# A four-layer graph network on one core: inverse degree scaled behind the product, GpSimd makes round 0's f16 parts, round 0's first two products in other PSUM banks

**Profiler page.** The page is one execution under the profiler, slowest core; times in us unless marked ns, Lnnn a source line. Parts: engine busy times, 40 slices in busy tenths (PEclk is TensorE's granted clock), DMA queues, the critical chain, the costliest instruction groups (busy, mean ns, idle before and its releaser), DMA issues.

```text
span 1074.9 us, 24651 instructions
## 1 busy us (share of the span) xinstructions
PE 1002.1 (93%) x10246; PEld 596.3 (55%) x10246; DVE 521.0 (48%) x1025; ACT 275.7 (26%) x561; POOL 90.0 (8%) x108
## 2 busy tenths in 40 slices
PE   0479999999999999999999999999999999999997
PEld 0367777777546556444465444564445644447454
DVE  7899999975422344211242332242233434345434
ACT  0889999995200000100000000000000001112100
POOL 4610000002131200000000000000000000000100
PEclk9999999999999999999999999999999999999999
DMA  8338778879898847887669786598765997745951
GB/s 254 83 100 342 322 323 345 328 323 375 259 363 338 319 183 287 334 330 265 233 244 418 284 312 244 194 409 335 299 243 207 355 387 267 300 154 210 417 207 34
DMA packets 60044, 301.61 MB, mean 281 GB/s; under 512 B 10634, under 2 KB 14620, under 8 KB 56413
## 3 DMA queue, kind: packets, MB, share of 16 engines
q1 hardware_dynamic: 56650, 291.26, 70.7%
q0 software_dynamic: 3344, 9.67, 2.8%
HBM read 238.05 MB, written 62.87 MB: 280 GB/s over the span
## 4 chain that ended last, share of the span: by engine, by line
PE 87%; DVE 3%; issue 3%; ACT 3%; POOL 1%; DMA 1%; ACTq 0%; DVEq 0%; SPq 0%
PE ps L1598 49%; PE ps L1591 19%; PE ps L1693 6%; PE ps L1720 6%; PE ps L1510 2%; PE ps L1554 2%; PE ps L1541 2%; POOL arena L573 1%; ACT arena L1272 1%; ACT arena L1271 1%; DVE arena L805 1%; DMA edge_table<-arena 1%; DMA arena<-in_edge_w 0%; PE ps L1449 0%; DVE arena L801 0%
## 5 line engine op out<-in xcount | busy, mean ns | idle before, releaser
L1598 PE MATMUL ps<-arena 125*128 125x500 f32 (+2 forms) x700 | 267.8, 537 | 0.0
L1598 PE MATMUL ps<-arena,parts_even 125*128 125x500 f32 (+2 forms) x700 | 267.5, 537 | 0.0
L1598 PEld LDWEIGHTS ps<-arena,parts_even 125*128 125x128 f32 x700 | 130.5, 188 | 125.8 <-issue 111.3
L1598 PEld LDWEIGHTS ps<-arena 125*128 125x128 f32 x700 | 130.3, 188 | 124.9 <-issue 110.4
L965 DVE TENSOR_TENSOR arena<-ps,arena 128x500 f32<-128x500 f32 (+2 forms) x28 | 17.4, 623 | 296.9 <-PE ps L1598 296.9
L1356 ACT ACTIVATE arena<-arena,bcol 128x500 f32<-128x500 f32 (+2 forms) x28 | 18.7, 667 | 482.4 <-DVE arena L968 482.4
L1591 PE MATMUL ps<-arena 125*128 125x500 f16 (+3 forms) x700 | 137.7, 352 | 1.0 <-DVE arena L965 0.9
L1271 ACT ACTIVATE arena<-ps 128x450 f16<-128x450 f32 (+1 forms) x187 | 116.2, 621 | 9.9 <-PE ps L1720 9.9
L1720 PE MATMUL ps<-arena 64*128 64x52 f16 (+1 forms) x6300 | 97.3, 176 | 18.5 <-ACT arena L1272 14.4
L801 DVE TENSOR_TENSOR arena<-arena 128x5376 f16<-128x5376 f16 (+1 forms) x38 | 110.8, 2914 | 0.0
L1272 ACT ACTIVATE arena<-ps 128x450 f32<-128x450 f32 (+1 forms) x187 | 109.5, 586 | 0.0
(11 more groups left out here) (190 smaller groups left out, 731.9 us busy)
## 6 DMA issues: line engine op xcount, KB each, us to landing
arena<-weight_mats SPq DMA_DIRECT2D x20, 3250.0 KB, 11.6
arena<-weight_mats SPq DMA_DIRECT2D x20, 3000.0 KB, 10.1
arena<-count_mats SPq DMA_DIRECT2D x15, 3125.0 KB, 17.6
weight_mats<-arena SPq DMA_DIRECT2D x25, 1562.5 KB, 8.0
count_mats<-arena SPq DMA_DIRECT2D x25, 781.2 KB, 3.9
arena<-weight_mats SPq DMA_DIRECT2D x4, 2437.5 KB, 8.7
arena<-weight_mats SPq DMA_DIRECT2D x4, 2250.0 KB, 8.2
arena<-count_mats SPq DMA_DIRECT2D x3, 2343.8 KB, 13.0
```

Of the source, the lines that this page charges most:

```text
L1598: ins = t.matmul(o, xs[:, k, :], rhs, start=(k == 0), stop=(k == NC - 1))
```

**Old kernel.**

| what | us |
|---|---|
| median of three runs | 1078.72 |
| profiled execution | 1076.68 |
| span of the profile | 1074.9 |
| TensorE busy | 1002.1 (93%) |
| VectorE busy | 521.0 (48%) |
| ScalarE busy | 275.7 (26%) |
| GpSimd busy | 90.0 (8%) |
| mean granted TensorE clock | 0.993 |

**Task.**

```python
def mean_agg(x, src, dst, n):
    s = segment_sum(x[src], dst, num_segments=n)
    deg = segment_sum(ones(src.shape[0]), dst, num_segments=n)
    return s / maximum(deg, 1.0)[:, None]

# layer 0
agg = segment_sum(x[src], dst);  h = x + agg
x = layernorm(x + x @ Wres + bres + maximum(h @ W1 + b1, 0) @ W2 + b2)
# layer 1: twice
h = features + mean_agg(features, src, dst, n)
h = relu((h @ Wa.T + ba) @ Wb.T + bb)
# layer 2: four steps with normalised edge weights and tanh
# layer 3: sum over edges of (x @ W + b + edge features @ We + be), relu
```

**Change tried.** Three edits in the path that this input takes.

- The inverse degree is no longer a row that scales the aggregate's columns. VectorE's `mean` (PSUM times `inv_deg`) goes, and ScalarE copies the sum to `T1` unscaled. The scaling is done in `layer_1` by one multiply-add for each chunk in place of one add for each group. The store of `inv_row` and its broadcast loads go.
- Round 0's f16 parts (a cast and a subtraction for each group) move from VectorE's `rest_0` to GpSimd's `split_rows`, placed among the own entries; the first own addition follows the fourth split.
- Round 0's `product1` of groups 0 and 1 write banks 6 and 7 in place of 2 and 3, and are issued ahead of the waits for the last copies of the build. The ring's later loads wait for the end of the last sum, not for its copy.

```diff
+        def first_bank(q, general):
+            return 6 + q if q < 2 and not general else 2 + q % 2
...
-                sp.wait_ge(deg_ok, 1)
-                sp.dma_start(inv_row.rearrange("c t -> t c"), inv_n[:, :],
-                             allow_slow_non_contiguous=True).then_inc(inv_out, 16)
...
-                sp.wait_ge(inv_out, 16)
-                row = inv_row.rearrange("c t -> (c t)").rearrange("(o n) -> o n", o=1)
...
-                sp.wait_ge(sum0_out, PAIRS + 1)
+                sp.wait_ge(agg0_done, PAIRS + 2)
...
+                def split_rows(g):
+                    cs = slice(GROUP_AT[g], GROUP_AT[g + 1])
+                    pool.wait_ge(v_ready, g + 1)
+                    nc.gpsimd.tensor_copy(parts(1)[:, 0, cs, :], Xn[:, cs, :]).then_inc(high_ok, 1)
+                    pool.wait_ge(high_ok, g + 1)
+                    nc.gpsimd.tensor_tensor(parts(1)[:, 1, cs, :], Xn[:, cs, :], parts(1)[:, 0, cs, :],
+                                            ALU.subtract).then_inc(parts_ready, 1)
...
+                make_own(0, 1, 0)
+                for g in range(4):
+                    split_rows(g)
+                add_own(0, 1, 0)
+                make_own(1, 1, 1)
+                split_rows(4)
+                split_rows(5)
+                add_own(1, 1, 1)
+                split_rows(6)
...
-                v.tensor_tensor(y, bank(4 + i, n), bias(r + 1, n), ALU.add).then_inc(s2_read, 1)
+                    for c in range(n):
+                        ins = v.scalar_tensor_tensor(y[:, c, :], bank(4 + i, n)[:, c, :], inv_n[:, GROUP_AT[g] + c:GROUP_AT[g] + c + 1],
+                                                     brow[0:NP, r + 1, :], ALU.mult, ALU.add)
+                    ins.then_inc(s2_read, 1)
...
                     moments_0(g)
-                    if g:
-                        rest_0(g - 1)
                     scales_0(g)
-                rest_0(GROUPS - 1)
+                dve.wait_ge(parts_ready, GROUPS)
                 for q in range(GROUPS, 3 * GROUPS):
-                    mean(q)
...
+                    if not general and r in (1, 2, 7):
+                        act.wait_ge(item_used, item_no[(r, g, 0)] + 1)
+                        act.wait_ge(s2_done, q - 1)
+                        s.activation(T1[i][:, 0:n * NP], ps[:, i, 0:n * NP], ACT.Copy).then_inc(sum_taken, 1)
...
+                pe.wait_ge(sum0_out, PAIRS)
+                product1(0)
+                product1(1)
                 pe.wait_ge(counts_out, UNITS * PAIRS)
                 pe.wait_ge(weights_out, UNITS * PAIRS + OUT_PAD)
-                pe.wait_ge(sum0_out, PAIRS)
-                product1(0)
                 for g in range(1, GROUPS):
-                    if g < GROUPS - 1:
+                    if 1 < g < GROUPS - 1:
                         product1(g)
```

More of the change, by code:

```diff
@@ L115, in build_program @@
         weight_mats = nc.dram_tensor("weight_mats", (PAIRS, 2, 128, NC * NP), F32).ap()
-        inv_row = nc.dram_tensor("inv_row", (NC, NP), F32).ap()
         dinv_row = nc.dram_tensor("dinv_row", (NC, NP), F32).ap()
@@ L320, in build_program @@
         fold_ps = sem("fold_ps")
-        inv_out = sem("inv_out")
-        inv_in = sem("inv_in")
         dinv_ok = sem("dinv_ok")
@@ L329, in build_program @@
         squares_ok = sem("squares_ok")
+        high_ok = sem("high_ok")
         own_ok = sem("own_ok")
@@ L624, in ones, with make_own @@
                     return ident16[0:NP, 0:NP].unsqueeze(1).to_broadcast([NP, n, NP])
[L626 to L629, removed]
+                def make_own(j, r, g):
                     n = chunks_of(g)
@@ L633, in fast, with add_own @@
                                             .to_broadcast([NP, n, NP]), ALU.mult).then_inc(own_ok, 1)
+                def add_own(j, r, g):
                     block = own_of(r, g)
                     pool.wait_ge(own_ok, j + 1)
-                    nc.gpsimd.tensor_tensor(block, block, more, ALU.add).then_inc(own_in, 1)
+                    nc.gpsimd.tensor_tensor(block, block, own_block[j % 2][:, 0:chunks_of(g), :], ALU.add).then_inc(own_in, 1)
+                def split_rows(g):
[5 more added lines that the diff above has]
+                                            ALU.subtract).then_inc(parts_ready, 1)
+                for c in range(3):
+                    gather(c)
+                pool.wait_ge(deg_ok, 1)
+                make_own(0, 1, 0)
[7 more added lines that the diff above has]
+                split_rows(6)
+                for j, (r, g) in enumerate((r, g) for r in (1, 2) for g in range(GROUPS)):
+                    if j >= 2:
+                        make_own(j, r, g)
+                        add_own(j, r, g)
                 for c in range(3, NC):
@@ L879, in layer_1 @@
                 dve.wait_ge(s2_done, q + 1)
-                v.tensor_tensor(y, bank(4 + i, n), bias(r + 1, n), ALU.add).then_inc(s2_read, 1)
+                if general:
+                    v.tensor_tensor(y, bank(4 + i, n), bias(r + 1, n), ALU.add).then_inc(s2_read, 1)
+                else:
+                    for c in range(n):
+                        ins = v.scalar_tensor_tensor(y[:, c, :], bank(4 + i, n)[:, c, :], inv_n[:, GROUP_AT[g] + c:GROUP_AT[g] + c + 1],
+                                                     brow[0:NP, r + 1, :], ALU.mult, ALU.add)
+                    ins.then_inc(s2_read, 1)
                 dve.wait_ge(s2_read, q + 1)
@@ L945, in finish @@
                     layer_3(q, True)
[L947 to L955, removed]
             def convolve(q):
@@ L1011, in scales_0 @@
                                        ALU.mult, ALU.mult).then_inc(scale_ready, 1)
[L1013 to L1018, removed]
             def attributes(c):
@@ L1235, in roots, with relu_bias @@
                 s.activation(degr[:, :], degr[:, :], ACT.Sqrt).then_inc(sq_ok, 1)
-            def relu_bias(q):
+            def relu_bias(q, general):
                 r, g = divmod(q, GROUPS)
@@ L1242, in relu_bias @@
                     act.wait_ge(s2_done, q - 1)
-                s.activation(T2[q % 2][:, 0:n], ps[:, 2 + q % 2, 0:n], ACT.Relu,
+                s.activation(T2[q % 2][:, 0:n], ps[:, first_bank(q, general), 0:n], ACT.Relu,
                              bias=bcol[:, 0:1]).then_inc(t2_ready, 1)
@@ L1318, in after_build @@
                 if not general:
-                    relu_bias(0)
+                    relu_bias(0, general)
                     for g in range(GROUPS):
@@ L1322, in after_build @@
                         if g + 1 < GROUPS:
-                            relu_bias(g + 1)
+                            relu_bias(g + 1, general)
                         act.wait_ge(var_ready, g + 1)
@@ L1339, in after_build @@
                     if r == 0:
-                        relu_bias(q)
+                        relu_bias(q, general)
                     if general and r == 7 and g == 0:
@@ L1439, in product1 @@
                 n = chunks_of(g)
-                bank = 2 + q % 2
+                bank = first_bank(q, general)
                 if r == 0:
```

**Outcome.** New time over old: 0.9946, so faster.

The kernel after takes 1073.78 us (median of 16 runs, 1069.49 to 1075.40), the kernel before 1078.48 us (16 runs, 1075.72 to 1082.41). The ratio is 0.9946, with a 95% interval of 0.9931 to 0.9961: 4.7 us, or 0.54%, faster. The time lies in the range given and on the side of the sum. Of the chances, the 0.21 for faster by over 0.5% came in, by a little: the interval (0.39% to 0.69% faster) reaches past half a per cent on both sides.

What follows compares the result with a forecast made beforehand. TensorE was taken to bound the kernel, with gains only between the build and round 1: 1.0 + 0.5 + 1.5 + 0.7 - 0.5 = 3.2 us off 1078.72, or 1075.5 us, between 1071.5 and 1079.0.

Steps and rivals of the forecast that it cites:

- the broadcasts it drops share the DMA queues with loads that TensorE does not wait for either: DMA queues in round 1: dropping the inverse degree's broadcasts was to gain nothing, as TensorE was busy 66.00 of 66.00 us.
- the inverse degree's part was to give nothing by itself: Scaling behind the product: ScalarE's copy replaces a VectorE pass that TensorE does not wait for; no gain claimed.
- The earlier start of the first product: Start of round 0: free banks let first products follow the sum's copy, at 245.91 not 246.95 us; about 1.0 us gained.
- The clock of these products: First four matmuls of round 0, 3.44 us at low clock: a shorter gap might keep the clock up; 0.5 us gained.
- The gap of TensorE late in round 0: The 2.37 us gap: without VectorE's cast and subtraction between moments and scales, about 1.5 us of it goes.
- The low clock behind the gap: Matmuls after round 0's late 2.37 us gap: some 0.7 us of low clock was to go with it.
- GpSimd in the way: Round 0: the first own addition waits for four GpSimd splits, estimated 2.2 us each; TensorE may lose about 0.5 us.
- The strongest way to the other side: GpSimd's f32 cast and subtraction take twice the f16 operation; seven splits and own additions hold up round 1; about 1083 us.

**Why the prediction was right in its range and wrong in one step.**

The forecast was 1075.5 us, 3.2 us off, in a range of 1071.5 to 1079.0; measured were 1073.78 us, 4.7 us off (ratio 0.9946, 0.9931 to 0.9961). Side and range were right. One step was wrong, and that the forecast held all the same was luck: the change itself, by dropping broadcasts that the forecast put at nothing, repairs what that step left out.

**Main cause.** The stretch from the build to round 1 became 5.25 us shorter (33.66 to 28.41 us from ScalarE's copy of the last sum to round 1's first group of fifty matmuls), and the DMA queue delivers the matrix of counts for round 1's third group of nodes early enough to keep that gain only because the change also drops the 1.6 MB of broadcasts of the inverse degree from it. With the row's store and its broadcasts put back, read by nothing, and all else as after, round 0 was as short (28.42 us) and the kernel took 1080.71 us, 1.0014 of before: TensorE stood 3.79 us in front of the third group, and the twenty matmuls behind that took 6.89 us in place of 4.42. Conversely, with the broadcasts in the queue and the inverse degree computed as before, moving the store of another row (`dinv_row`, 3125 four-byte elements) behind the loads of the third and fourth group brought the gain back: 1074.44 us, 0.9959 of before, and no wait.

**The step that failed: "the broadcasts it drops share the DMA queues with loads that TensorE does not wait for either".** That was read from a round 1 with no idle time before. It is true there, but by 1.4 us only: the third group's matrix was ready at 295.94 us, and TensorE came at about 297.3. The sum then took 3.2 us off round 0, which moves TensorE's arrival forward, and did not ask when the matrix comes. The parts of the change without the dropped broadcasts show what becomes of it. With only round 0's f16 parts moved to GpSimd, round 0 was 3.0 us shorter and the kernel took 1078.70 us beside 1079.77 for the kernel before; with only the first two products in other banks, 4.5 us shorter and 1079.57 us; with both and the inverse degree as before, 5.2 us shorter and 1080.70 us. The intervals of all three include no change. By the traces rounds 1 and 2 took 1.5, 3.8 and 6.1 us longer than before, which gives back half of the first gain, most of the second and more than all of the third. The terms could not be added up without the load's time beside them.

**Half open: the inverse degree's part was to give nothing by itself.** On TensorE that is what the traces show: rounds 1 and 2 take 163.70 us before and 163.72 after, and the inverse degree's part alone left round 0 at 33.74 us and the stretch from the copy of the last sum to the end at 829.4 us, as before. Its measured time was 2.9 us lower, though (1076.56 beside 1079.77, ratio 0.9973, 0.9953 to 0.9993), and the trace, which is of a run of 1080.67 us, does not show why; this stays open.

**The terms of round 0: the mechanism right, four sizes off.**
- The earlier start of the first product: 1.0 us forecast. It starts 0.05 us behind the end of the copy of the last sum and not 1.04 us, so 0.99 us.
- The clock of these products: 0.5 us forecast. The four matmuls took 1.95 us in place of 3.44, 1.49 us less. TensorE had idled 0.95 us in front of them, not 1.93, and the granted clock stayed at its upper level (2.4 GHz).
- The gap of TensorE late in round 0: 1.5 us forecast, and it fell from 2.37 to 0.50 us, by 1.87.
- The low clock behind the gap: 0.7 us forecast. The sixth group's second product took 1.56 us and not 2.69 us, and the first ten matmuls of round 1 behind it 2.31 in place of 2.58, together 1.40 us.
- GpSimd in the way: 0.5 us forecast for TensorE's wait for GpSimd's first addition of own entries, 0.83 us measured. Its cast took 0.61 us and its subtraction 1.16 us, 1.77 us a split where 2.2 had been estimated.

The five measured terms come to 0.99 + 1.49 + 1.87 + 1.40 - 0.83 = 4.92 us of the 5.25, where 3.2 had been forecast; the rest is not broken down here. The strongest way to the other side was to be GpSimd's seven splits of the rows into f16 parts, with operations of twice the f16 time. They did not become what round 1 waits for beyond the 0.83 us, and the f32 subtraction took 1.16 us beside 1.06 for the f16 addition. What could take the whole gain was the DMA queue, had the broadcasts stayed in it.

**Contention on VectorE.** Before, a subtraction that started at 265.94 us, beside a GpSimd addition from 265.87 to 266.94, took 1.54 us in place of 0.69. The Trainium skill, "SBUF — State Buffer", section "SBUF: two separate sides", says that VectorE instructions with two SBUF inputs and GpSimd take turns for a shared port pair, and that the loser waits for the whole instruction. The trace before agrees with that to 0.15 us: 0.69 us behind the end of the addition would be 267.63, and the subtraction ended at 267.48. After, the VectorE operation that could collide is the small one that makes the shifts; it took 0.16 to 0.28 us, as it mostly came at the end of GpSimd's subtraction (263.22 + 1.16 = 264.38 us, with the shift at 264.24 for 0.16 us).

**The queue.** In the kernel after, the load of the third group's matrix is issued at 269.95 us, and GpSimd's addition to it starts at 294.72, as the load lands. Up to 276 us the queue moves what stands ahead, at 383 GB/s in the last 2 us. For the 6.6 us behind that it is busy with nearly nothing: the elements of `dinv_row`, whose store was issued at 254.95 us.

DMA view of the kernel after, 276 to 282.6 us, and the windows of the same kernel around it (last column GB/s).

```profile
DMA packets 3094, 0.11 MB, mean 16 GB/s; under 512 B 3079, under 2 KB 3079, under 8 KB 3094
```

```profile
274.00:276.00 2.00, 2.00 (x11) 1.10 (x10) 0.00 (x0) 0.50 (x2) 1.36 (x2) 1.00 0.96 383
276.00:278.00 2.00, 2.00 (x14) 1.27 (x13) 0.34 (x2) 1.42 (x4) 0.08 (x1) 1.00 0.53 49
278.00:284.00 6.00, 6.00 (x32) 2.78 (x31) 1.49 (x7) 1.17 (x3) 4.40 (x6) 1.00 0.71 24
284.00:288.00 4.00, 4.00 (x21) 1.77 (x20) 0.00 (x0) 0.59 (x1) 0.00 (x0) 1.00 0.80 148
288.00:300.00 12.00, 12.00 (x62) 5.97 (x61) 2.67 (x7) 0.59 (x1) 2.03 (x2) 1.00 1.02 424
```

From 276 to 282.6 us some 3100 packets move a tenth of a megabyte; up to 288 us the queue moves 148 GB/s, and only then is it back at 424. The Trainium skill, "DMA: Bandwidth & Descriptors", section "Rules for kernel authors", says that a transfer whose last dimension isn't contiguous becomes one descriptor for each element, and its section "Queues, rings and completion order" that descriptors are taken in the ring's order. Both agree with these rows, and with the run in which only that store was moved behind the loads, with the broadcasts in the queue: the matrix was ready 41.8 us after the copy of the last sum in place of 50.5.

**What to carry to other kernels.**

An engine that is never idle in a stretch can have little slack towards its loads all the same, and a gain upstream beyond that slack turns into a wait: write the time when the data are ready beside the time when the engine arrives (here 295.94 and 297.3 us) before adding up gains. What a load waits for is found in the order of its queue and not at the instruction that issues it; small transfers and scattered stores that "nobody waits for" count when they stand ahead of one that somebody will wait for. Parts of a change that measure as nothing alone (here 0.9996 and 1.0006) can still carry the gain of the whole (0.9946), so undo single parts of the whole as well as trying them alone.

**What the runs showed of the hardware.**

- A wait in the midst of dense matmuls can cost clock as well as its own length. After the waits of 3.79 and 4.07 us for the third group, twenty matmuls of 125x500 took 6.89 and 6.09 us, at a mean granted clock of 0.63 and 0.72; in the run with only the first two products in other banks, after a wait of 3.44 us, and with only the f16 parts on GpSimd, after 1.26 us, twenty took 4.42 us at 1.00. Two windows of the run with the broadcasts back (third column from the right the granted clock):

```profile
286.00:300.00 14.00, 10.21 (x50) 4.93 (x49) 2.67 (x7) 0.59 (x1) 2.03 (x2) 0.90 0.96 329
300.00:307.00 7.00, 7.00 (x29) 3.34 (x28) 0.26 (x1) 0.00 (x0) 0.52 (x1) 0.71 1.03 421
```

- The first two products in other banks alone shortened round 0 by 4.53 us, more than the 2.48 us of their first two terms (0.99 + 1.49): the subtraction that had met GpSimd's addition before now ran ahead of it (at 267.20 us, 0.69 us long, with the addition at 269.42), the one a group later met GpSimd's next operation, which makes own entries (1.39 us, at 270.87, with GpSimd at work from 270.44 for 1.27 us), and the late gap fell to 0.91 us with matmuls at the full clock behind it. Which operations of two engines meet is a matter of a microsecond or two.
- The build, in which the engines do the same work in all eight kernels, came to the copy of its last sum at 245.53 us in one profile and at 248.57 to 249.90 us in the other seven. In all seven TensorE stands for 2.4 to 3.8 us early in the build with nothing in the profile that it waits for; in the profile before it is 0.9 us. No run here shows what it waited for. The spans of two single profiles can therefore differ by some us for reasons that lie ahead of the stretch compared.
